# Interleaving narrow and wide batches in the weighted sums of a four-layer GNN kernel, with six gather slots and waits carried by the adds

## The diff under test

It has five parts.

1. **Order of the batches.** The 28 narrow batches (`FRONT`) alternate with the first 28 wide ones (`REAR`): narrow, wide, narrow, wide; 14 wide ones of the widest window are left for the end (`TailBatch`). A narrow batch always has half 0 of the incidence buffer, a wide one half 1. The late groups go 2, 1, 2, 1 as their batches do.
2. **Six gather slots** in this stage instead of four (`SLOTS`), with six source-number rows; `AHEAD` becomes 6 for every ring of the kernel.
3. **The weights move to ScalarE.** VectorE writes the plain one-hot as bf16 into `hi1`. ScalarE copies the four weights of a partition and runs four ACTIVATEs of 128x64 with the weight as scale, which write `onehot`. Its copies of the next source numbers stand behind that.
4. **The adds carry their wait.** Instead of a wait ahead of the address's register operation, the wait is on the add itself, in the third layer's stage and in the fourth's.
5. The places of the late adds are loaded ahead of the wait for the last tile's add.

```
-AHEAD = 4
+AHEAD = 6
...
+FRONT, REAR = (STEPS[:3], STEPS[3:])
+REAR_TURN = REAR[0].turn0
+PAIRS = REAR_TURN // 2
+TAIL = 2 * (STEPS[-1].turn1 - REAR_TURN) - 2 * PAIRS
+SLOTS = 6
...
 class WeightedBatch:
...
+    def __init__(self, i, k, step):
+        self.h, self.b = k % 2, i * 4 + k
+        if k % 2 == 0:
+            n, self.tiles = i * 2 + (k // 2 - step.turn0), TURN_TILES
+        else:
+            n, self.tiles = i * 2 + (k // 2 - 2 * (step.turn0 - REAR_TURN)), TURN_TILES // 2
+        self.place(step, n)
+        self.groups = [WeightedGroup(i, u) for u in ((0, 1), (2,), (3, 4), (5,))[k]]
...
 def weighted_slots(eng, body):
...
+    for first, last, front, rear in segments():
+        for k in range(4):
+            n = 4 * first + k
+            body(batch(n), batch(n - 1), batch(n - 2))
         if last > first + 1:
             with eng.Fori(first + 1, last) as i:
...
+                at = lambda k: WeightedBatch(i if k >= 0 else i - 1, k % 4, (front, rear)[k % 2])
+                for k in range(4):
+                    body(at(k), at(k - 1), at(k - 2))
+    for n in range(4 * PAIRS, 4 * PAIRS + TAIL + 1):
+        body(batch(n), batch(n - 1), batch(n - 2))
...
         @block.scalar
         def _(act):
-            first_ids(nc, m, act, idx_set, WEIGHTED_LATE)
+            oh.start(act)
+            first_ids(nc, m, act, idx_set, WEIGHTED_LATE, SLOTS)
...
+                for g in n.groups:
+                    plain.done(act, g.q)
+                    nc.scalar.copy(m.near[:, g.b, 0:J], m.ew[:, g.tiles()]).then_inc(weights_set, 1)
+                    act.wait_ge(weights_set, g.q + 1)
+                    for j in range(J):
+                        last = nc.scalar.activation(m.onehot[:, g.b, j, :], m.hi1[:, g.b, j, :], ACT.Copy,
+                                                    scale=m.near[:, g.b, j:j + 1])
+                    oh.inc(last)
+                for g in n.groups:
+                    if g.has_next():
                         g.gathered(act, gathered)
-                        nc.scalar.copy(m.idx[:, g.u, :], m.src[:, g.tiles(U * J)]).then_inc(idx_set, 1)
+                        nc.scalar.copy(m.idx[:, g.u, :], m.src[:, g.tiles(SLOTS * J)]).then_inc(idx_set, 1)
...
         @block.vector
...
                     for g in n.groups:
+                        oh.done(v, g.q, 2)
                         seg.done(v, g.q, 2)
-                        nc.vector.tensor_tensor(
-                            m.onehot[:, g.b], bc(ids.unsqueeze(1), [P, J, WIN]),
+                        plain.inc(nc.vector.tensor_tensor(
+                            m.hi1[:, g.b], bc(ids.unsqueeze(1), [P, J, WIN]),
                             bc(buf.late[:, ds(g.q, 1), :].rearrange("p a j -> p (a j)").unsqueeze(2), [P, J, WIN]),
-                            ALU.is_equal).then_inc(plain, 1)
-                        v.wait_ge(plain, g.q + 1)
-                        oh.inc(nc.vector.tensor_tensor(m.onehot[:, g.b], m.onehot[:, g.b],
-                                                       bc(m.ew[:, g.tiles()].unsqueeze(2), [P, J, WIN]), ALU.mult))
+                            ALU.is_equal))
...
-                    if k:
-                        v.wait_ge(chain, k)
-                    at = ds(places[k % 12], win)
-                    nc.vector.tensor_tensor(m.E[:, at], m.E[:, at], m.ps[2 + old.h][:, k * win:(k + 1) * win],
-                                            ALU.add).then_inc(chain, 1)
+                    at = ds(places[k % 12], win)
+                    add = nc.vector.tensor_tensor(m.E[:, at], m.E[:, at], m.ps[2 + old.h][:, k * win:(k + 1) * win], ALU.add)
+                    add.then_inc(chain, 1)
+                    if k:
+                        add.wait_op(chain, k, "sem-ge")
+                bases = window_bases(nc, v, m.base_i, old.groups[0].q + WEIGHTED_LATE, len(old.groups))
                 v.wait_ge(chain, last + 1)
-                bases = window_bases(nc, v, m.base_i, old.groups[0].q + WEIGHTED_LATE, len(old.groups))
...
```

More of the change, by code:

```diff
@@ L567, in slots, with gather_program @@
         body(peeled(s // per, s % per))
[L570 removed]
+def gather_program(nc, m, pool, rows, table, idx_set, used, gathered, turns, groups=NG, slots=U):
     def group(i, u):
[L573 removed]
+        g = i * slots + u
         pool.wait_ge(idx_set, g + 1)
[L575 removed]
+        used.done(pool, g, slots)
         pool.sem_inc(turns, 1)
@@ L580, in group, with first_ids @@
                 bass.IndirectOffsetOnAxis(ap=m.idx[:, u, j:j + 1], axis=0)).then_inc(gathered[u], 16)
-    with pool.Fori(0, groups // U) as i:
-        for u in range(U):
+    with pool.Fori(0, groups // slots) as i:
+        for u in range(slots):
             group(i, u)
-    for u in range(groups % U):
-        group(groups // U, u)
-def first_ids(nc, m, act, idx_set, first=0):
-    for u in range(U):
+    for u in range(groups % slots):
+        group(groups // slots, u)
+def first_ids(nc, m, act, idx_set, first=0, slots=U):
+    for u in range(slots):
         nc.scalar.copy(m.idx[:, u, :], m.src[:, (first + u) * J:(first + u + 1) * J]).then_inc(idx_set, 1)
@@ L1686, in tiles, with has_next @@
     def tiles(self, ahead=0):
-        return ds(self.i * (U * J) + ((WEIGHTED_LATE + self.u) * J + ahead), J)
+        return ds(self.i * (SLOTS * J) + ((WEIGHTED_LATE + self.u) * J + ahead), J)
+    def has_next(self):
+        return not isinstance(self.q, int) or self.q + SLOTS < NG - WEIGHTED_LATE
+assert SLOTS * PAIRS + TAIL == NG - WEIGHTED_LATE and max(s.cols for s in FRONT) * NT <= WEIGHTED_BATCH
+assert all(s.turn0 % 2 == 0 for s in FRONT) and PAIRS > STEPS[-1].turn0 - REAR_TURN
 def weighted_slots(eng, body):
-    turns2 = STEPS[-1].turn1 // 2
@@ L1694, in weighted_slots, with batch @@
-    tail = STEPS[-1].per // 2
-    def batch(i, k):
-        if i < 0:
-            return None
-        s = next((e for e in STEPS if e.turn0 <= 2 * i < e.turn1))
-        return WeightedBatch(s, i, k % s.per)
-    for s in STEPS:
-        first, last = s.turn0 // 2, min(s.turn1 // 2, turns2)
-        for k in range(s.per):
-            body(batch(first, k), batch(first, k - 1) if k else batch(first - 1, -1),
-                 batch(first, k - 2) if k > 1 else batch(first - 1, k - 2))
+    def batch(n):
+        if n < 0:
+            return None
+        if n >= 4 * PAIRS + TAIL:
+            return None
+        if n >= 4 * PAIRS:
+            return TailBatch(n - 4 * PAIRS)
+        i, k = n // 4, n % 4
+        return WeightedBatch(i, k, rear_step(i) if k % 2 else front_step(i))
@@ L1803, in _ @@
         def _(v):
-            for r in (oh, late_added, summed):
+            for r in (plain, late_added, summed):
                 r.start(v)
```

80 lines of the change are left out of this document (38 added, 42 removed).

## The computation

```
def gcn_conv(x, W, b, src, dst, ew, num_nodes):
    deg = jax.ops.segment_sum(ew, dst, num_segments=num_nodes) + 1.0
    dinv = jax.lax.rsqrt(deg)
    norm = dinv[src] * ew * dinv[dst]
    h = x @ W
    msg = norm[:, None] * h[src]
    agg = jax.ops.segment_sum(msg, dst, num_segments=num_nodes)
    agg = agg + h * (1.0 / deg)[:, None]
    return agg + b
```

## The kernel as it stood

| | us |
|---|---|
| median of 3 runs (7113.81 to 7160.23) | 7134.53 |
| the profiled execution's own time | 7144.57 |
| its span | 7142.8 |
| third layer's stage, first time (4505.7 to 5196) | 690.3 |
| third layer's stage, second time (5308 to 5979) | 671.0 |
| fourth layer's stage, first time (6116 to 6558) | 442.0 |

### One profiled run, no edit

The page is one execution under the profiler, slowest core; times in us unless marked ns, Lnnn a source line. Parts: engine busy times, 40 slices in busy tenths (PEclk is TensorE's granted clock), DMA queues, the critical chain, the costliest instruction groups (busy, mean ns, idle before and its releaser), DMA issues. The chain is left out here.

```text
span 7142.8 us, 170601 instructions
## 1 busy us (share of the span) xinstructions
PE 5323.4 (75%) x50340; PEld 4102.1 (57%) x50340; DVE 4449.4 (62%) x14708; ACT 1931.1 (27%) x6234; POOL 4382.2 (61%) x4479
## 2 busy tenths in 40 slices
PE   5788899888887788888889887556744664576676
PEld 2677777655554565655566655456724563464564
DVE  8888888888985566666666644444344445444444
ACT  2333344444442233344455522100000000100000
POOL 0777777777772577777777775455425552462562
PEclk9555555677776799999988898777867787788788
DMA  3555556666662444444445533457824585674673
GB/s 81 144 151 154 161 170 178 191 197 203 218 221 85 112 109 109 106 121 116 129 143 154 155 89 64 147 201 266 306 93 174 216 322 185 194 247 154 208 257 126
DMA packets 491040, 1188.90 MB, mean 166 GB/s; under 512 B 224849, under 2 KB 259023, under 8 KB 461781
## 3 DMA queue, kind: packets, MB, share of 16 engines
q1 hardware_dynamic: 282778, 678.93, 27.8%
q0 software_dynamic: 167936, 262.17, 16.2%
q10 hardware_dynamic: 40032, 244.07, 8.8%
HBM read 916.33 MB, written 265.18 MB: 165 GB/s over the span
## 5 line engine op out<-in xcount | busy, mean ns | idle before, releaser
L578 POOL DMA_INDIRECT node_arrays<-tab,gather_ids x3920 | 3828.2, 977 | 1689.5 <-issue 1444.7
L1000 PE MATMUL bank<-node_arrays 128*128 128x147 bf16 (+5 forms) x3528 | 710.3, 377 | 255.5 <-ACT node_arrays L952 248.1
L1789 PE MATMUL bank<-node_arrays 128*64 128x72 f32 (+3 forms) x13720 | 698.9, 271 | 192.9 <-DMA node_arrays<-inc 161.0
L1789 PEld LDWEIGHTS bank<-node_arrays 128*64 128x64 f32 x13720 | 675.0, 164 | 202.0 <-DMA node_arrays<-inc 89.7
L1833 DVE TENSOR_TENSOR node_arrays<-node_arrays,bank 128x3 f32 (+5 forms) x2352 | 377.2, 160 | 539.0 <-issue 103.0
L1531 PEld LDWEIGHTS bank<-identity,node_arrays 128*80 128x80 f32 x3136 | 397.3, 164 | 547.8 <-DMA node_arrays<-tab,gather_ids 451.5
L578 POOL DMA_INDIRECT edge_weights<-tab,gather_ids x512 | 484.3, 946 | 368.7 <-issue 281.1
L1013 PE MATMUL bank<-onehot,node_arrays 128*128 128x64 f32 x3136 | 665.9, 382 | 43.1 <-ACT onehot L966 37.2
L1556 DVE TENSOR_SCALAR node_arrays<-node_arrays,window_node_ids 64x512 f32<-64x512 int32 x392 | 202.5, 516 | 781.4 <-PE bank L1531 426.4
L1000 PEld LDWEIGHTS bank<-node_arrays 128*128 128x128 bf16 x3528 | 412.6, 133 | 435.9 <-ACT node_arrays L952 248.0
L1013 PEld LDWEIGHTS bank<-onehot,node_arrays 128*128 128x128 f32 x3136 | 599.1, 285 | 90.4 <-ACT onehot L966 54.4
(11 more groups left out here) (273 smaller groups left out, 7997.9 us busy)
## 6 DMA issues: line engine op xcount, KB each, us to landing
node_arrays<-inc SPq DMA_DIRECT2D x52, 2352.0 KB
node_arrays<-inc SPq DMA_DIRECT2D x60, 1764.0 KB
node_arrays<-in_dst_rows SPq DMA_DIRECT2D x784, 128.0 KB
node_arrays<-tab,gather_ids POOLq DMA_INDIRECT x3936
inc<-node_arrays ACTq DMA_DIRECT2D x36, 1176.0 KB
node_arrays<-inc SPq DMA_DIRECT2D x28, 1400.0 KB
node_arrays<-inc SPq DMA_DIRECT2D x28, 1344.0 KB, 8.6
node_arrays<-inc SPq DMA_DIRECT2D x12, 2940.0 KB
```

The costliest lines, as they stand in the source:

```text
L578: nc.gpsimd.indirect_dma_start(rows[:, u * J + j, :], None, table, bass.IndirectOffsetOnAxis(ap=m.idx[:, u, j:j + 1], axis=0)).then_inc(ga ...
L1000: last = nc.tensor.matmul(build_banks[j][:, 0:g.stretch.width], scaled[g.b][:, j, k, :], mark[:, g.b, j, 0:g.stretch.width], start=(k == 0 ...
L1789: last = nc.tensor.matmul(out, buf.table[:, t, :], inc[:, :, t, :], start=(t < 2), stop=(t >= NT - 2))
```

## Expected

VectorE's adds were taken to bound the third layer's narrow half and the fourth layer, incidence loads the wide half. Third layer -233, fourth -120, first two +3: -350 from 7144.6, 6795 profiled, 6785 us median; range 6700 to 6930.

## On the chip

The kernel now needs 5.3% less time.

The changed kernel takes **6755 us** (median of 4 runs, 6748 to 6772); the kernel before took 7137 beside it (7114 to 7160). The ratio is 0.9468, 95% interval 0.9432 to 0.9505. The forecast was 6785 with a range of 6700 to 6930. The profiled execution took 6747.8 us, its span 6746.0; before it was 7144.6, so 397 us are to be found.

The account below looks back on a forecast made before the run.

Parts of the forecast that it names:

- Adds: VectorE's adds, third and fourth layers: carried waits cut the pitch from 0.30 to 0.19 to 0.20 us, 0.105 less each.
- The rival (6975): The waits give nothing: the adds' pitch stays 0.30 us and the fourth layer gains nothing; 6975 us, chance 0.07.
- The ring of a pair: Third layer, narrow plus wide batch: VectorE and TensorE in turn take 9.6 to 10.2 us + d, d the narrow product.
- light pairs: Third layer, 14 narrow-wide pairs with windows of 3 and 2 with 4 targets: 15.3 us each, paced by GpSimd's gathers.
- The rival in which VectorE's sequencer runs ahead: Third and fourth layers: the next places load under the last adds, shrinking gaps of 0.97 and 1.21 us; 6730, chance 0.15.
- The slower rival: Third layer: a pair's loads land together and DMA idles during both products, 24 to 29 us a pair; 7350, chance 0.03.
- The rival in which DMA and TensorE's clock hold the pairs: Third layer: wide loads stay at 295 GB/s, light pairs at the slow clock's 16 us; 6875, chance 0.20.
- Heavy pairs: Third layer: 2 pairs (5 with 7 targets) at 17.2 us, 4 (5 with 8) at 18.0, from DMA's 0.30 to 0.34 MB/us.
- The tail: Third layer's 14 wide batches at the end: bound by DMA in both kernels, 108 us in place of 116.
- Jostling: Limits lying close together get in each other's way: 10 us off the third layer's gain, leaving -233.
- The fourth layer: VectorE is the bound; shorter adds give -63 us, less 3 for jostling, twice: -120.
- The first two layers: One more register operation at two of four group boundaries of GpSimd's gathers costs 0 to 60 us; +3 taken.

Follow-up runs that it names:

- fixed_places: Changed kernel with the adds' waits by themselves again, but most adds of the third and fourth layers going to constant addresses; 6763 us in one run.
- three_gathers: Changed kernel with each late group of the third layer's stage gathering three of its four tiles, the third's rows read twice; 6740 us, ratio 0.9444.
- split_loads: Changed kernel with each third-layer incidence batch loaded in two parts, each reissued once the same part has been multiplied; 6686 us, ratio 0.9377.
- adds_only: Kernel before the change, with only the adds of the third and fourth layers made to carry their waits; 6828 us, ratio 0.9555.

## Afterwards

### Why the prediction was right, and where it was not

**Adds, right.** A pitch of 0.195 was forecast and 0.19 measured; fixed_places shows the reason given for it. The Trainium skill's "VectorE: DVE Perf Modes", section "The DRAIN you can't avoid", says that the semaphore costs nothing extra. No run here leaves the semaphore out, so none tests that sentence as it stands; what fixed_places shows is that a wait by itself ahead of a constant address costs no more than a carried one with a computed address (2.28 and 2.27 us for twelve adds). The rival (6975) fell because the adds here compute a register, 57 ns, and in that order it stood behind the wait.

**Who gains what, right in sum.** The ring of a pair at 9.6 to 10.2 + d was a fair bound, a little high: with the 14.6 us that three_gathers leaves, and narrow products of 5.1 to 5.2 us on the mean there, it is 9.4 + d. GpSimd's 15.0 as the light pairs' pace is shown by the rows above and by three_gathers. The rival in which VectorE's sequencer runs ahead is refuted by 0.94 and 1.18 us ahead of the second adds, where 0.97 and 1.21 stood. The slower rival needed pairs of 24 us and more; the longest of the changed kernel take 17.6 to 18.1 us on the mean. The rival in which DMA and TensorE's clock hold the pairs is refuted for the light ones (15.0, GpSimd's pace) and for those with 4 and 7 targets (15.2 at 335 GB/s where it had 16.4 or more at 295); in the heavy pairs it named the right two engines.

**Heavy pairs: the right number, partly by luck.** 17.2 and 18.0 us were forecast from 0.30 to 0.34 MB/us; they took 106 / 6 = 17.7. The step took the best 100 us of the trace before (339 GB/s) for what DMA can do; split_loads moved 375. What held the pairs was the reload of a buffer behind its own slow product, 10.5 + 7.2 us: DMA full in the first part and not in the second, which on the mean looks like a lower ceiling. The product had been put at 6.2 us at most. A step that reads a ceiling from a window needs to ask whether the queue was full in it.

**The tail, mis-sized.** 108 forecast, 118 measured, 116 before. "Bound by DMA in both kernels" was the step that was too simple, for the same reason: two products run back to back (6.75 and 4.29 us after 4.28 of waiting), and their buffers are reloaded only behind them. In the changed kernel's tail the landings still come together (4.28 us of waiting, then 4.74 before the next two products), and the 8 us taken off were not there. Split loads gave 97.

**Jostling, mis-sized.** 10 us were taken off the third layer; the stages did without (-244 for the -243 before that deduction), partly because the pairs of 4 and 7 targets took 15.2 where 15.9 stood.

**The fourth layer, mis-sized: -146 where -120 stood.** The eight batches with windows of 9 were put at 11.5 to 12.9 us, from bytes at the same ceiling; they take 11.1, VectorE's pace, at 292 GB/s. (3.2 - 2.2) x 8 = 8 us and the 3 of jostling make 11 of the 13 us that each time brought more; the other 2 are not assigned.

**The first two layers**: +3 forecast, nothing to be seen: 1413 gathers for 1410 in the same stretch of the first, 1460 in both kernels from 2400 to 4300 us.

**ScalarE's weights and six slots**: a group's four ACTIVATEs take 1.06 us, under the 1.6 allowed, and TensorE waits for them once in the sixteen light pairs, 0.7 us. Taken off VectorE, the 1.5 us a pair came out as 15.0 against 15.6 in light pairs. The six slots alone are worth nothing that shows in the time. The places loaded ahead of the last wait (part 5) were not tested by themselves: the gap ahead of the late adds is 0.74 us with it and 0.89 in adds_only, which lacks it.

**Traffic.** The first 450 us of the stage were put at 260 GB/s and moved some 300 (274 and 332): an error of the sum, as the bytes listed for the pairs give about 290 by themselves.

**Still open**: why TensorE's product of 72 columns takes 3.3 in one batch and 4.9 in the next. Rows show that this long one follows idle time (3.80 us ahead of its late group). With split loads the heavy pairs' granted clock went from 0.86 to 0.94, and one of their narrow products took 2.85 + 2.68 = 5.5 us where 7.17 stood. How much of their gain is the clock and how much the earlier start of the load wasn't separated.

### What to carry to other kernels

Look at what stands between a wait and its instruction in the engine's own order: a register operation of 57 ns behind a wait cost 0.1 us an add, 4.5 of 5.3 per cent here, and letting the instruction carry its wait took it away. Two batches that lack opposite things are worth alternating, though here the floor of the scarcer engine (gathers) leaves only some 35 us a stage to it. Before a stretch is called bound by DMA, follow one buffer around, from its load to the next load: if the period is product plus reload, split the load, so that its first part can be reissued while the second is still being multiplied. Once the pieces keep DMA full, bytes are the limit after all.

### What the hardware showed that I had not expected

- DMA moved 375 GB/s over 90 us (share 1.02) with loads cut into pieces of 3 to 5 KB (25 source tiles of 30 or 48 columns of 4 bytes), where whole batches had reached 339 over the best 100 us of the kernel before. The pieces did not slow it, and they are not what made it faster: during a reload of whole batches it moved 363 as well. What changed is that DMA had no gap.
- In the first layer TensorE's granted clock was 0.61 in one profile and 0.84 in another, and the stretch of 1800 us held the same work (1410 and 1413 gathers).
- A pitch of 0.195 us for adds with a register operation each: 57 ns of the sequencer hide entirely under the add before.
